# Value products two units at a time, with new orders in the attention part

### What does this kernel compute?

```python
q = (layernorm(x) @ Wq)          # x: 128 tokens x 512 for each sequence
k, v = split(ctx @ Wkv)          # ctx: 128 x 256
q, k = rope(q), rope(k)
w = softmax(q @ k.T / 4)         # for each head
x = x + (w @ v) @ Wout + bout
z = layernorm(x)
h = silu(z @ w_gate.T) * (z @ w_up.T)   # weights: 4-bit values times group scales
y = h @ w_down.T
x = x + y / rms(y)
```

### Which lines change?

`values` is issued for two units at a time where it can be, and the order of the steps on all five engines is written anew around it; the functions themselves stay as they are, but for the wait on the bias load, which moves into `add_bias`. Of 64 units, those that stand next to another `values` rise from 10 to 58. The order of TensorE, loop body (the prologue and epilogue are changed in the same manner; in them units 6 and 7 of tile 0, 0 and 1 of tile 5, and 6 and 7 of tile 6 stay single):

```diff
             for t in range(1, 5):
-                n, p = t + 2, t - 1
-                unit_transpose(2 * t, MC, sem.qlo_done, t + 2)
-                e_transpose(t, 0)
-                values(p, 6)
-                e_transpose(t, 1)
-                values(p, 7)
+                x_transpose(t + 2)
                 v_project(t + 1)
-                out_transpose(p, 0)
-                x_transpose(n)
-                scores(t, 3)
+                scores(t, 4)
+                e_transpose(t, 2)
+                out_transpose(t - 1, 1)
                 unit_transpose(2 * t + 1, MA, sem.v_copied, t + 2)
-                scores(t, 4)
+                q_project(t + 2, 0)
+                attn_transpose(t - 1)
+                e_transpose(t, 3)
+                scores(t, 5)
                 values(t, 0)
-                out_transpose(p, 1)
-                e_transpose(t, 2)
-                q_project(n, 0)
-                scores(t, 5)
-                e_transpose(t, 3)
                 values(t, 1)
-                ctx_transpose(n)
-                q_project(n, 1)
-                attn_transpose(p)
+                ctx_transpose(t + 2)
                 scores(t, 6)
+                q_project(t + 2, 1)
+                e_transpose(t, 4)
                 values(t, 2)
-                e_transpose(t, 4)
+                values(t, 3)
                 scores(t, 7)
-                k_project(n)
                 e_transpose(t, 5)
-                q_transpose(n)
-                values(t, 3)
-                out_project(p, 0)
+                k_project(t + 2)
                 scores(t + 1, 0)
                 e_transpose(t, 6)
-                k_transpose(n)
+                q_transpose(t + 2)
+                out_project(t - 1, 0)
+                values(t, 4)
+                values(t, 5)
                 scores(t + 1, 1)
-                values(t, 4)
                 e_transpose(t, 7)
-                values(t, 5)
-                out_project(p, 1)
+                out_project(t - 1, 1)
+                k_transpose(t + 2)
                 scores(t + 1, 2)
-
-            unit_transpose(10, MC, sem.qlo_done, 7)
-            values(4, 6)
-            e_transpose(5, 0)
-            values(4, 7)
+                unit_transpose(2 * (t + 1), MC, sem.qlo_done, t + 3)
+                values(t, 6)
+                values(t, 7)
+                e_transpose(t + 1, 0)
+                scores(t + 1, 3)
+                e_transpose(t + 1, 1)
+                out_transpose(t, 0)
```

The openings of VectorE and GpSimd:

```diff
 @@ VectorE
             stats(0)
             mean_variance(0)
+            angles()
             normalise(0)
-            angles()
             ctx_lo(0)
+            key_weight_low(0)
             x_lo(0)
-            key_weight_low(0)
             key_weight_low(1)
             query_weight_low(0)
             query_weight_low(1)
             query_weight_low(2)
             query_weight_low(3)
             rope_k(0)
+            unpack(0, (0,))
             stats(1)
             mean_variance(1)
-            unpack(0, (0,))
+            k_lo(0)
             rope_q(0)
-            k_lo(0)
             normalise(1)
-            unpack(0, (1,))
             q_lo(0)
             x_lo(1)
-            unpack(0, (2, 3))
+            unpack(0, (1, 2, 3))
             ctx_lo(1)
             rope_q(1)
...
 @@ GpSimd
+            set_zeros(b.kstack[1])
+            set_values()
+            rstd(0)
             set_zeros(b.kstack[0])
-            rstd(0)
-            set_values()
             rope_add_k(0)
             rstd(1)
+            value_weight_low(0)
             rope_add_q(0)
-            value_weight_low(0)
             value_weight_low(1)
             out_weight_low(0)
```

The loops of ScalarE and VectorE:

```diff
 @@ ScalarE
             for t in range(1, 5):
-                n, p = t + 2, t - 1
-                exps(t, 1)
-                et_copy(p, 7)
-                gu_copy(2 * t, MC)
-                exps(t, 2)
+                av_copy(t - 1, 1)
                 et_copy(t, 0)
+                x_hi(t + 2)
                 v_copy(t + 1)
-                av_copy(p, 1)
-                x_hi(n)
+                exps(t, 3)
                 et_copy(t, 1)
-                exps(t, 3)
                 gu_copy(2 * t + 1, MA)
+                exps(t, 4)
                 et_copy(t, 2)
-                exps(t, 4)
-                ctx_hi(n)
                 et_copy(t, 3)
+                ctx_hi(t + 2)
                 exps(t, 5)
+                exps(t, 6)
+                attn_hi(t - 1)
                 et_copy(t, 4)
-                attn_hi(p)
-                exps(t, 6)
+                et_copy(t, 5)
+                av_copy(t, 0)
                 exps(t, 7)
-                q_hi(n)
-                av_copy(t, 0)
-                et_copy(t, 5)
-                k_hi(n)
+                q_hi(t + 2)
                 exps(t + 1, 0)
                 et_copy(t, 6)
-
-            et_copy(4, 7)
-            exps(5, 1)
-            gu_copy(10, MC)
-            exps(5, 2)
+                exps(t + 1, 1)
+                et_copy(t, 7)
+                k_hi(t + 2)
+                gu_copy(2 * (t + 1), MC)
+                exps(t + 1, 2)
...
 @@ VectorE
             for t in range(1, 5):
-                n, p = t + 2, t - 1
-                if t >= 2:
-                    residual(t - 2)
-                divide(p, 0)
+                stats(t + 3)
+                mean_variance(t + 3)
                 maxima(t, 3)
-                x_lo(n)
-                unpack(t + 1, (0,))
+                divide(t - 1, 0)
+                x_lo(t + 2)
+                divide(t - 1, 1)
                 maxima(t, 4)
-                divide(p, 1)
-                unpack(t + 1, (1,))
+                unpack(t + 1, (0, 1))
                 maxima(t, 5)
-                ctx_lo(n)
-                rope_q(n)
                 maxima(t, 6)
+                ctx_lo(t + 2)
+                rope_q(t + 2)
+                unpack(t + 1, (2,))
+                attn_lo(t - 1)
                 maxima(t, 7)
-                attn_lo(p)
-                rope_k(n)
-                unpack(t + 1, (2,))
+                rope_k(t + 2)
                 maxima(t + 1, 0)
+                q_lo(t + 2)
+                maxima(t + 1, 1)
                 unpack(t + 1, (3,))
-                maxima(t + 1, 1)
-                q_lo(n)
+                residual(t - 1)
+                maxima(t + 1, 2)
+                k_lo(t + 2)
                 normalise(t + 3)
-                k_lo(n)
-                if t + 4 < tiles:
-                    stats(t + 4)
-                    mean_variance(t + 4)
-                maxima(t + 1, 2)
```

More of the change, by code:

```diff
@@ L213, in _ @@
             spread_q(0)
-            load_x(4)
[L215 to L218, removed]
+            load_piece(1)
+            load_x(2)
+            load_x(3)
+            load_ctx(2)
+            load_ctx(3)
+            load_x(4)
+            spread_k(1)
+            spread_q(1)
+            spread_k(2)
+            load_piece(2)
+            spread_q(2)
             sp.dma_start(c.bout[:, :], A_bout.rearrange("(a n) -> a n", a=1).broadcast_to([P, DIM])).then_inc(
                 sem.bout_loaded, 16)
[L221 to L227, removed]
             for t in range(1, 5):
@@ L518, in _ @@
             exps(0, 0)
+            exps(0, 1)
             q_hi(1)
-            exps(0, 1)
+            exps(0, 2)
             k_hi(1)
+            exps(0, 3)
             gu_copy(0, MC)
-            exps(0, 2)
             et_copy(0, 0)
+            et_copy(0, 1)
             v_copy(1)
             x_hi(2)
-            exps(0, 3)
-            et_copy(0, 1)
-            exps(0, 4)
             gu_copy(1, MA)
             et_copy(0, 2)
+            et_copy(0, 3)
+            exps(0, 4)
+            ctx_hi(2)
@@ L532, in _ @@
             exps(0, 5)
-            ctx_hi(2)
-            et_copy(0, 3)
-            gate_up_scales()
             et_copy(0, 4)
+            av_copy(0, 0)
             exps(0, 6)
-            av_copy(0, 0)
+            et_copy(0, 5)
             exps(0, 7)
-            et_copy(0, 5)
             et_copy(0, 6)
+            et_copy(0, 7)
+            k_hi(2)
             q_hi(2)
-            k_hi(2)
             exps(1, 0)
+            exps(1, 1)
+            gu_copy(2, MC)
+            exps(1, 2)
@@ L583, in _ @@
+            exps(5, 4)
+            et_copy(5, 2)
+            et_copy(5, 3)
             gu_copy(11, MA)
-            exps(5, 3)
-            et_copy(5, 1)
-            exps(5, 4)
+            exps(5, 5)
             ctx_hi(7)
[L588 to L591, removed]
             exps(5, 6)
@@ L596, in _ @@
             exps(5, 7)
+            attn_hi(4)
             q_hi(7)
+            et_copy(5, 6)
+            et_copy(5, 7)
             k_hi(7)
             exps(6, 0)
-            et_copy(5, 6)
+            av_copy(5, 1)
             exps(6, 1)
-            et_copy(5, 7)
+            et_copy(6, 0)
             exps(6, 2)
-            exps(6, 3)
-            av_copy(5, 1)
-            et_copy(6, 0)
+            v_copy(7)
```

(268 more changed lines are left out.)

177 lines of the change are left out of this document (84 added, 93 removed).

### What does the profiler show before the change?

One profiled execution on the slowest core, in us unless ns is written; L12 is line 12 of the kernel. 1 busy time (PEld: TensorE's weight loads), 2 busy tenths in 40 slices (PEclk: granted clock), 3 DMA queues, 4 the chain that ended last, 5 costly groups with the idle time before them and its releaser, 6 DMA issues.

```text
span 364.7 us, 6361 instructions; the slowest of 8 cores (362.5 to 364.7 us)
## 1 busy us (share of the span) xinstructions
PE 331.5 (91%) x2172; PEld 261.3 (72%) x2172; DVE 274.9 (75%) x492; ACT 257.0 (70%) x592; POOL 158.3 (43%) x151
## 2 busy tenths in 40 slices
PE   0475897899999999999999998999999999999994
PEld 0344675687877778787787776887888878888873
DVE  3777889599797987988999979866666585655563
ACT  1724496688979898887999887656576676666552
POOL 8059408013040310604002266867556696565643
PEclk9995999699999999999999999999999999999999
DMA  6849688942939659197660000000000020000003
GB/s 173 257 79 121 152 120 99 125 78 52 123 60 126 100 78 125 31 123 182 113 88 1 2 2 0 1 2 0 1 2 0 0 103 15 0 0 3 0 0 115
DMA packets 17455, 24.19 MB, mean 66 GB/s; under 512 B 6416, under 2 KB 7440, under 8 KB 17296
## 3 DMA queue, kind: packets, MB, share of 16 engines
q1 hardware_dynamic: 17424, 23.79, 38.2%
HBM read 9.11 MB, written 2.10 MB: 31 GB/s over the span
## 4 chain that ended last, share of the span: by engine, by line
PE 83%; DVE 9%; POOL 3%; ACT 3%; issue 2%; POOLq 0%; DVEq 0%; ACTq 0%
PE et_ps L1802 8%; PE et_ps L1101 8%; PE scores L1784 7%; PE misc_c L1090 7%; PE scores L1785 7%; PE misc_a L1090 6%; PE misc_b L1090 6%; PE av_ps L1187 6%; PE scores L1165 4%; PE misc_b L1802 4%; PE av_ps L1802 4%; PE misc_a L1784 4%; PE misc_a L1785 4%; PE misc_b L1101 3%; PE misc_c L1101 2%
## 5 line engine op out<-in xcount | busy, mean ns | idle before, releaser
L444 ACT ACTIVATE e<-scores,shift 128x128 f32<-128x128 f32 x256 | 73.5, 394 | 8.3 <-DVE shift L827 6.5
L1594 POOL TENSOR_TENSOR part<-part 128x512 f32<-128x512 f32 x43 | 57.8, 1345 | 29.1 <-DVE part L1713 29.0
L1713 DVE SCALAR_TENSOR_TENSOR part<-scores,gu_scale_columns,part 128x512 f32<-128x512 f32 x58 | 43.3, 748 | 27.7 <-ACT part L1652 27.2
L1652 ACT ACTIVATE part<-scores,gu_scale_columns 128x512 f32<-128x512 f32 x58 | 39.9, 687 | 29.9 <-PE scores L1785 29.9
L1784 PE MATMUL scores<-zT,w_gu 128*128 128x512 f32 x116 | 46.5, 401 | 1.5 <-DVE part L1713 1.5
L269 POOL TENSOR_TENSOR qr<-qr,sine_products 128x512 f32<-128x512 f32 x8 | 10.2, 1279 | 84.7 <-DVE sine_products L803 84.7
L827 DVE TENSOR_REDUCE shift<-scores 128x4 f32<-128x512 f32 x64 | 43.5, 685 | 3.0 <-PE scores L1165 2.9
L1785 PE MATMUL scores<-zT,w_gu 128*128 128x512 f32 x116 | 45.3, 390 | 0.0
L453 ACT ACTIVATE et<-et_ps 128x512 f32<-128x512 f32 x64 | 39.5, 625 | 6.6 <-PE et_ps L1101 5.3
L1101 PE MATMUL et_ps<-ident,e 128*128 128x128 f32 x256 | 40.6, 282 | 0.0
L1601 POOL TENSOR_TENSOR h<-part,h 128x512 fp32r<-128x512 f32 x21 | 27.5, 1309 | 25.8 <-ACT h L1672 25.8
(11 more groups left out here) (141 smaller groups left out, 700.7 us busy)
## 6 DMA issues: line engine op xcount, KB each, us to landing
kstack<-kT SPq DMA_DIRECT2D x48, 128.0 KB, 4.6
qstack<-qT SPq DMA_DIRECT2D x24, 256.0 KB, 7.1
x_all<-in_x SPq DMA_DIRECT2D x8, 256.0 KB, 6.4
out<-x_all SPq DMA_DIRECT2D x8, 256.0 KB, 2.0
dn_scale<-in_L_ffn_down_scales SPq DMA_DIRECT2D x1, 1408.0 KB, 7.2
ctx<-in_ctx SPq DMA_DIRECT2D x8, 128.0 KB, 7.7
wkv_raw<-in_L_xattn_Wkv SPq DMA_DIRECT2D x2, 512.0 KB, 8.4
wq_raw<-in_L_xattn_Wq SPq DMA_DIRECT2D x1, 1024.0 KB, 9.7
```

Source lines behind the costliest of these rows:

```text
L444: last = act.activation(b.e[u % 2][:, i * P:(i + 1) * P], S[u % 2][:, i * P:(i + 1) * P], ACT.Exp, bias=b.shift[u % 2][:, i:i + 1])
L1594: engine.tensor_tensor(x[:, :], x[:, :], b.part[kind][1][i % RING][:, :], ALU.add).then_inc(sem.up_added if kind else sem.gate_added, 1)
L1652: act.activation(part[:, :], bank[:, :], ACT.Copy, scale=scale).then_inc(sem.act_scaled, 1)
L1713: dve.scalar_tensor_tensor(out=part[:, :], in0=bank[:, :], scalar=scale, in1=part[:, :], op0=ALU.mult, op1=ALU.add).then_inc(sem.dve_scale ...
```

### How fast was the old version?

| | |
|---|---|
| median of 3 runs | 366.59 us (365.22 to 366.78) |
| profiled execution, its own time | 366.54 us |
| its span (slowest core) | 364.7 us |
| TensorE matmuls busy over the span | 331.5 us, 91% |
| TensorE busy, 0 to 30 / 30 to 60 / 60 to 95 us | 11.26 / 26.22 / 31.81 us |
| TensorE busy, 95 to 130 / 130 to 165 / 165 to 200 us | 35.00 / 35.00 / 34.44 us |
| ScalarE busy, the same three | 29.68 / 30.20 / 32.81 us |
| VectorE busy, the same three | 31.12 / 29.28 / 32.74 us |
| `values` matmuls (L1187) | 512, 26.7 us busy |

### Did it help?

New time over old: 0.9943, so faster.

The changed kernel takes 365.06 us, the median of 20 runs; the kernel before takes 366.61 us. The ratio of the two is 0.9943, with a 95% interval of 0.9930 to 0.9955: faster by 0.57%, about 2.1 us. The forecast was 359 us, with a range of 353.5 to 364.5 us; the time lies just above that range.

The account below looks back on a forecast made before the run. TensorE was taken as the bound where the change acts: 366.6 - 6.7 (merges) - 2 (opening) + 1 (new waits) = 358.9 us. Predicted 359 us, 8 times in 10 between 353.5 and 364.5 us.

Parts of the forecast that it names:

- 24 such merges: Value products on TensorE: 64 units go from 59 separate runs to 35, each merge saving about 0.28 us, 6.7 us together.
- the new opening: Start of the kernel: low part of q ahead of unpacking, against a later first normalisation; net 2 us off.
- new waits: In the loop: the second unit of a pair needs its copy earlier and ScalarE is nearly always busy; 1 us added.
- the two buffers of the exponentials: Slower case: pairs hold back ScalarE, TensorE waits about 0.3 us per merge; about 369 us; chance of slower 0.08.
- one of these rows as a length: Opening of the kernel before: 4.2 us of nibble unpacking on VectorE stand ahead of the low part of q of tile 0.
- a gain from the low part of q of tile 0: Opening: this part comes ahead of the nibble unpacking, 4.2 us of which stood before it on the chain.
- a delay of 2 us by GpSimd's memsets: Opening: a stack memset and those of v precede the first reciprocal root, delaying the first normalisation by some 2 us.
- a stretch of which the forecast said that TensorE hardly waits: From 60 us to the end TensorE was said to hardly wait, and to be busy throughout from 95 to 165 us.

### Why the forecast of 359 us missed

**What the forecast said.** TensorE sets the pace of the loop; two units of value products issued together save about 0.28 us against two lone ones; 24 such merges give 6.7 us; the new opening gives a net 2 us; new waits take back 1 us. From 366.6 us this made 359 us. Measured were 365.06 us, a gain of 1.5 us by the medians and 2.1 us by the ratio.

**The merge was priced right.** From the kernel before to the changed kernel with its bias additions cut to one column, the period of the loop falls from 21.77 to 20.56 us, which is 0.30 us for each of the four merges in a tile. With the merges of the loop undone in the changed kernel, the period is 21.86 us, which makes it 0.33 us, and the kernel takes 367.25 us, no faster than before. This holds for the 16 merges of the loop; the other eight were not measured by themselves. The Trainium skill, in "TensorEngine Tiling (Array Packing)", section Key Properties, says that changing the tiling mode drains TensorE. The trace agrees: the transposes behind 32-column products take 0.59 in place of 0.44 us, after a lone unit and after two.

**The step that failed is the last term, the new waits, 1 us forecast.** In the runs the new waits of the loop and its exit are about 4.5 us, and they have another cause than the one named. The forecast looked to ScalarE and to the two buffers of the exponentials. Behind the loop more is missing, as told below. The main cause is that GpSimd's bias additions of 1.28 us, which the new order puts beside the fourth unpacking step of each iteration, four of them in a row at the exit of the loop, stretch VectorE's unpacking instructions: one of 0.64 us takes 1.60 us. TensorE needs the unpacked weights next and waits. With every bias addition kept but moved behind that step, the kernel takes 360.51 us, 4.55 us less than the changed kernel, and 1.5 us from the forecast. In the loop the cost is 21.22 - 20.56 = 0.66 us a tile, 2.0 us from tile 1 to tile 4. The fourth wait is the one at the exit: from the products of unit 0 to those of unit 6 of tile 4, core 3 takes 13.26 us and core 7 takes 14.43 us, against 12.06 us with the additions moved, which is 1.2 or 2.4 us more. TensorE waits 1.0 us there in four cores and 2.2 us in four, and three of the latter then have a mean clock of 0.89 for 15 us, against 1.00 in the others. From the value products behind that wait to the end of their span these three take 211.9 to 212.1 us and the other five 210.4 to 210.8 us, so the lower clock costs some 1.4 us more. The metric is the slowest core, so it pays for this in full.

The sign of this was in the trace of the kernel before: an instruction of the same kind took 1.57 and 1.65 us in the chain of its opening where it takes 0.64 us elsewhere. The forecast used one of these rows as a length, and did not ask what stretched it, nor where the new GpSimd order would put its additions. In the loop of the kernel before VectorE's stretched steps didn't matter, as TensorE never waited for them. With TensorE 1.2 us faster per tile and the additions now just ahead of a step that it waits for, they did.

**The opening.** Forecast were 2 us net: a gain from the low part of q of tile 0 ahead of the unpacking, less a delay of 2 us by GpSimd's memsets ahead of the first normalisation. The first scores start at 38.27 in place of 38.99 us in core 3, a gain of 0.7 us, and 1.9 us between the slowest cores (40.13 to 38.27). At that point the gain is below the 2 us forecast. The delay was larger than forecast: x of tile 0 is normalised at 12.9 in place of 8.5 us. The gain was larger as well: in core 3 TensorE waits 1.5 in place of 4.4 us for the low part of q of tile 0, and the transposes of x of tile 1 come at 29.3 in place of 30.2 us, 1.0 us earlier in spite of the delay. Then the landing of the stacked q, 8.2 us in the chain, sets the first scores. Putting the first normalisation back ahead of the memsets and of the angles, and nothing else, made the kernel slower, 368.77 us, because it then ran beside one and took 4.59 us. A gain that the forecast did not have came on top: the kernel before has three bias additions in its opening, and with its additions cut to one column it took 364.10 us, 2.4 us less, all of it gained ahead of the loop. There TensorE waited 2.8 to 3.4 us for exponentials, at 64 to 65 us, in a stretch of which the forecast said that TensorE hardly waits; with the cut it waits 1.2 to 1.7 us. The new order has no additions there. This part of the gain is luck.

**Where the rest of the missing gain lies.** Core 3 shows it, as its clock was not lowered at the exit of the loop. The products of unit 6 of tile 4 have the same steps ahead of them in both orders of TensorE. They start at 153.29 us before the change and at 147.82 us after it:

```profile
153.29 0.42 PE L1187 MATMUL av_ps<-et,v 128*32 128x128 f32 x8
```

```profile
147.82 0.65 PE L1183 MATMUL av_ps<-et,v 128*32 128x128 f32 x16
```

That is 5.5 us gained, and it adds up: 18 merges at 0.30 us, 0.7 us at the first scores and some 2.5 us from the additions moved out of the opening, less 3.2 us of waits in the loop and at its exit, make 5.4 us. From there to the end of the span the changed kernel takes 210.4 us against 209.3 us, so 1.1 us are lost again, where the forecast had a gain of 1.7 us by the other six merges. With the bias additions moved it takes 210.3 us, so they are not the cause. Between 180 and 190 us TensorE is busy 8.52 of 10 us, before the change all 10. Its longest wait there is again behind an addition of GpSimd, that of the down weights (VectorE, GpSimd and TensorE of core 3):

```profile
181.67 2.36 DVE L66 TENSOR_SCALAR value<-packed 128x256 uint32<-128x256 uint32 x1
```

```profile
181.38 2.38 POOL L138 TENSOR_TENSOR w_dn<-fw,w_dn 128x1024 fp32r<-128x1024 f32 x1 [13.33 <-ACT w_dn L498]
```

```profile
186.61 0.50 PE L1161 MATMUL scores<-kstack,qstack 96*128 96x256 f32 x2 [1.10 <-ACT e L449]
```

The unpacking instruction takes 2.36 us where it takes 0.40 us elsewhere; the maxima behind it come late, ScalarE waits 2.1 us for them, and TensorE 1.1 us for the exponentials. In the kernel before that addition starts at 191.35 us, and the unpacking instruction that it meets takes 0.45 us. No run moved this addition, so its part is read from the traces and not shown by a run, and of the 2.8 us by which this part falls short of the forecast some 1.7 us stay open. In the slowest cores 3.9 us are gained up to the same products (155.32 to 151.38 us) and 2.5 us lost behind them, with the lower clock in it, which leaves the 1.4 us by which the span fell.

The Trainium skill, in "SBUF — State Buffer", section Who interferes with whom, says that VectorE and GpSimd share a pair of ports that one of them holds for a whole instruction, and that a VectorE instruction with two inputs in SBUF contends with a GpSimd instruction that reads SBUF. The trace agrees: the unpacking's last instruction, which reads two operands from SBUF, took 1.60 us beside an addition that reads SBUF, and 0.63 us without it. Instructions with one input were held too: the first of the step at the exit took 1.43 in place of 0.28 us.

### What carries over to other kernels?

Where short products with a narrow output stand between full-size ones on TensorE, group them: here each merge of two groups saved 0.30 us. When an engine is made faster, redo the orders of the engines that feed it: look for instructions of theirs that last two or three times their usual length, see what ran beside them, and keep that off the steps that end just before a wait. On several cores also read the clock core by core, since a wait of 2 us can cost a core more than its length: here some 1.4 us more in three cores of eight.

### What was not expected of the hardware?

With the first normalisation put back ahead of the memsets, a VectorE instruction on 512 columns ran beside a GpSimd memset of 3.51 us and the start of the next one: it took 4.59 us in place of 0.54 us. In the changed kernel the same memset stretched two clamps of 64 columns on the angles from 0.2 to 3.4 us. The small instructions suffered nearly as much as the large one: the length added, 3.2 and 4.05 us, goes by the GpSimd instruction beside them and not by their own size.

VectorE and GpSimd side by side in the opening of the changed kernel:

```profile
8.51 0.22 DVE L724 SCALAR_TENSOR_TENSOR ang_c<-turns,ang_c 128x64 f32<-128x64 f32 x1
8.64 3.46 DVE L729 TENSOR_SCALAR ang_s<-ang_s 128x64 f32<-128x64 f32 x1
8.76 3.38 DVE L729 TENSOR_SCALAR ang_c<-ang_c 128x64 f32<-128x64 f32 x1
```

```profile
8.55 3.50 POOL L277 MEMSET kstack<- 96x4096 uint32 x1
```

At the exit of the loop four cores of the changed kernel (0, 2, 6 and 7) waited 2.2 us, and the other four 1.0 us. Three of the first four then had the lower clock, core 0 did not, and none of the others did. With the merges of the loop undone all eight cores waited 1.6 us at this place, and one of them (4) had a mean clock of 0.89 from 145 to 160 us. So the length of a wait does not settle by itself which core is hit.
